# First group norm tile by tile, with its products in a new order and later query weights split behind the start, on 8 cores

## The edit

- The first norm works tile by tile. Each tile's statistics are taken as its halves of x land, and the load of the key, value and query weights is cut into tiles between those of x. The mean's matmul takes the four partial means as they are and the reduction to one follows it; the squared deviation moves from VectorE to ScalarE; the constant and the factor of the variance come from two more matrices and one more matmul, so that two small VectorE operations go, in the second norm too.
- The first products are put in another order, high parts ahead of low parts, with other numbers of warm-up matmuls around the small matmuls.
- Unit 1 is now the second half of the first pair, so that it uses weights that are there. The query weights of the other pairs are scaled on GpSimd, rounded on ScalarE and their low parts made on GpSimd, one pair in the head and two during the steps, in place of eight operations of ScalarE and VectorE in the head. The core weights are split later.
- The output weights are loaded by pair into the place of the query weights, and the first factor into that of the core weights.

```diff
-    MSUM_AT = {(13, 1): 0, (14, 1): 1}
...
-    CORE_WEIGHTS_AT = {(0, 3): 0, (1, 1): 1, (1, 3): 2}
+    CORE_WEIGHTS_AT = {(2, 3): 0, (3, 0): 1, (3, 3): 2}
+    QUERY_WEIGHTS_SCALED_AT, QUERY_WEIGHTS_HIGH_AT, QUERY_WEIGHTS_LOW_AT = (
+        {(0, 2): 1, (1, 0): 2}, {(0, 3): 1, (1, 1): 2}, {(1, 0): 1, (1, 3): 2})
+    UNIT_ORDER = [(0, 0), (0, 1)] + [(p, 0) for p in range(1, PAIRS)] + [(p, 1) for p in range(1, PAIRS)]
...
-    WARM_BEFORE_MEAN, WARM_BEFORE_VARIANCE, WARM_BEFORE_PRODUCTS = (12, 4), 4, 2
+    WARM_FIRST, WARM_BESIDE_NORM = 12, (2, 3, 2, 2, 2, 2, 1)
...
-        wq_raw = pf[:].rearrange("p a b -> p (a b)")[:, 0:(PAIRS - 1) * C].rearrange(
-            "p (q t n) -> p q t n", q=PAIRS - 1, t=CT)
+        wq_raw = wo_raw[:, 0:PAIRS - 1, :].rearrange("p q (t n) -> p q t n", t=CT)
...
-        centred = osum[:, 0, :]
+        centred = [osum[:, c % 2, :] for c in range(CT)]
...
-        n1, n2 = Norm("n1", [(0, 2), (2, 4)]), Norm("n2", [(0, 1), (1, 2), (2, 3), (3, 4)])
...
+        n1, n2 = Norm("n1", [(0, 1), (1, 2), (2, 3), (3, 4)]), Norm("n2", [(0, 1), (1, 2), (2, 3), (3, 4)])
...
-        head = [("tile", 1, 0)] + [("max", 0, n) for n in range(3)] + [("tile", 1, 1), ("max", 0, 3), ("tile", 1, 2)]
-        head += [("max", 0, 4), ("max", 0, 5), ("tile", 1, 3), ("max", 0, 6), ("tile", 2, 0), ("max", 0, 7)]
-        head += [("turn values",)] + [("tile", 2, c) for c in range(1, CT)] + [("max", 1, 0), ("max", 1, 1)]
+        head = [("tile", 1, c) for c in range(2)] + [("max", 0, n) for n in range(3)]
+        head += [("tile", 1, c) for c in range(2, CT)]
+        head += [("max", 0, n) for n in range(3, 6)] + [("tile", 2, 0), ("max", 0, 6), ("max", 0, 7), ("tile", 2, 1)]
+        head += [("turn values",), ("tile", 2, 2), ("tile", 2, 3), ("max", 1, 0), ("max", 1, 1)]
...
+        def norm_columns(norm, b, bank):
+            first = b * PARTS if norm is n1 else 0
+            return bank[:, first:first + PARTS]
...
         @block.sync
         def _(sp):
             def load_x(c):
-                sp.dma_start(x1[:, c, :].rearrange("p (o n) -> p o n", o=1),
-                             x[0:1, c * P:(c + 1) * P].rearrange("o p h w -> p o (h w)")).then_inc(x_loaded[c], 16)
-            for c in range(CT):
-                load_x(c)
-            sp.dma_start(kvq_raw, kvq_w).then_inc(kvq_loaded, 16)
+                tile = x[0:1, c * P:(c + 1) * P].rearrange("o p h w -> p o (h w)")
+                for j in range(HALVES):
+                    sp.dma_start(x1[:, c, half(j)].rearrange("p (o n) -> p o n", o=1), tile[:, :, half(j)]
+                                 ).then_inc(x_loaded[c][j], 16)
+            def load_weights(c):
+                sp.dma_start(kvq_raw[:, c, :], kvq_w[:, c, :]).then_inc(kvq_loaded[c], 16)
+            def load_out_weights(p):
+                sp.dma_start(wo_raw[:, p, :], out_w[:, p, :]).then_inc(wo_loaded[p], 16)
+            load_x(0)
+            load_x(1)
+            load_weights(0)
+            load_x(2)
+            load_weights(1)
+            load_x(3)
+            load_weights(2)
+            load_weights(3)
             sp.dma_start(wq_raw, query_w).then_inc(wq_loaded, 16)
             sp.dma_start(last_raw, last_w).then_inc(last_loaded, 16)
             sp.dma_start(core_raw[:].rearrange("p t n -> p (t n)"), core_w).then_inc(core_loaded, 16)
-            sp.dma_start(wo_raw[:], out_w).then_inc(wo_loaded, 16)
-            sp.dma_start(first_raw[:], first_w).then_inc(first_loaded, 16)
             sp.dma_start(bias_col[:], bias_w).then_inc(bias_loaded, 16)
+            load_out_weights(PAIRS - 1)
             def max_to_row(s):
                 sp.wait_ge(max_done, s + 1)
                         sp.wait_ge(v_lo, 1)
                     sp.dma_start(rbc[0:64, r, :], bounce[r:r + 1, :].to_broadcast([64, HALF])
...
+                if s in (2, 4, 6):
+                    sp.wait_ge(wq_lo, PAIRS - 1)
+                    load_out_weights(s // 2 - 1)
+                if s == 8:
+                    sp.wait_ge(core_lo, len(CORE_WEIGHTS_AT))
+                    sp.dma_start(first_raw, first_w).then_inc(first_loaded, 16)
...
             def inverse_deviation(norm, b):
                 t = norm.batches[b]
-                pool.wait_ge(norm.var_kept, b + 1)
-                pool.tensor_tensor(norm.rstd[:, t], norm.gvar[:, t], neg_half[:, t], ALU.pow
+                pool.wait_ge(norm.vsum_done, b + 1)
+                pool.tensor_tensor(norm.rstd[:, t], norm.vsum[:, t], neg_half[:, t], ALU.pow
                                    ).then_inc(norm.rstd_done, 1)
             def centre(norm, c, dst):
...
+            def query_weights_scaled(q):
+                pool.tensor_tensor(wq_raw[:, q], wq_raw[:, q], n1.rstd[:].rearrange("p (t n) -> p t n", n=1).to_broadcast(
+                    [P, CT, P]), ALU.mult).then_inc(wq_scaled, 1)
+            def query_weights_low(q):
+                pool.wait_ge(wq_hi, q + 1)
+                pool.tensor_tensor(wql[:, q], wq_raw[:, q], wqh[:, q].bitcast(F32), ALU.subtract).then_inc(wq_lo, 1)
...
-            centre(n1, 0, centred)
-            inverse_deviation(n1, 0)
-            centred_low(n1, 0, centred)
-            centre(n1, 1, centred)
-            centred_low(n1, 1, centred)
-            inverse_deviation(n1, 1)
-            centre(n1, 2, centred)
-            centred_low(n1, 2, centred)
-            centre(n1, 3, centred)
-            centred_low(n1, 3, centred)
+            for c in range(2):
+                centre(n1, c, centred[c])
+                inverse_deviation(n1, c)
+                centred_low(n1, c, centred[c])
+            centre(n1, 2, centred[2])
+            inverse_deviation(n1, 2)
+            centre(n1, 3, centred[3])
+            inverse_deviation(n1, 3)
+            centred_low(n1, 2, centred[2])
+            centred_low(n1, 3, centred[3])
+            pool.wait_ge(wq_loaded, 16)
+            pool.wait_ge(n1.rstd_done, CT)
+            query_weights_scaled(0)
+            pool.wait_ge(wq_scaled, 1)
             pool.wait_ge(k_hi, 2)
             pool.wait_ge(kv_kept, 1)
             pool.tensor_tensor(ka[KD:P, half(1)], kv_full[0:KD, half(1)], ka[0:KD, half(1)].bitcast(F32),
                                ALU.subtract).then_inc(k_lo_pool, 1)
+            pool.wait_ge(k_lo_pool, 1)
+            query_weights_low(0)
             pool.wait_ge(q_hi, 1)
             pool.wait_ge(q_kept, 1)
...
+                    query_weights_scaled(QUERY_WEIGHTS_SCALED_AT[step])
+                if step in QUERY_WEIGHTS_LOW_AT:
+                    query_weights_low(QUERY_WEIGHTS_LOW_AT[step])
                 if step in OUT_WEIGHTS_AT:
...
+            act.wait_ge(consts_ready, 3)
+            act.activation(avg_var[:], neg_avg[:], ACT.Copy, scale=-float(PARTS) / N).then_inc(avg_ready, 1)
+            act.activation(avg_all[:], neg_avg[:], ACT.Copy, scale=-1.0).then_inc(avg_ready, 1)
+            def spread(norm, c):
+                act.wait_ge(norm.mean_kept, c + 1)
+                act.activation(norm.spread[:, c, :], norm.stats[:, c, :, 1], ACT.Square, bias=norm.neg_mean[:, c:c + 1]
+                               ).then_inc(norm.spread_done, 1)
+            def query_weights_high(q):
+                act.wait_ge(wq_scaled, q + 1)
+                hi(wqh[:, q], wq_raw[:, q], wq_hi)
+            spread(n1, 0)
             centred_high(n1, 0)
-            centred_high(n1, 1, (0,))
-            first_weights_high(0)
-            centred_high(n1, 1, (1,))
-            first_weights_high(1)
-            centred_high(n1, 2)
-            centred_high(n1, 3)
-            first_weights_high(2)
-            first_weights_high(3)
-            act.wait_ge(wq_loaded, 16)
-            for c in range(CT):
-                act.activation(wqh[:, :, c, :], wq_raw[:, :, c, :], ACT.Copy, scale=n1.rstd[:, c:c + 1]
-                               ).then_inc(wq_hi, 1)
+            for c in range(1, CT):
+                spread(n1, c)
+                if c < CT - 1:
+                    first_weights_high(c - 1)
+                centred_high(n1, c, (0,))
+                if c == CT - 1:
+                    first_weights_high(c - 1)
+                centred_high(n1, c, (1,))
+            first_weights_high(CT - 1)
...
+            query_weights_high(0)
...
-                    if g == 0:
-                        act.wait_ge(wq_lo, CT)
...
+                    if (s, k) in QUERY_WEIGHTS_HIGH_AT:
+                        query_weights_high(QUERY_WEIGHTS_HIGH_AT[s, k])
...
-                pe.wait_ge(norm.msum_done, b + 1)
-                pe.matmul(bank[:, 0:t.stop - t.start], neg_avg[:], norm.msum[:, t], start=True, stop=True
+                pe.wait_ge(norm.stat_done, t.stop * HALVES)
+                pe.matmul(norm_columns(norm, b, bank), neg_avg[:], norm.stats[:, t, :, 1], start=True, stop=True
                           ).then_inc(norm.mean_made, 1)
             def variance_within(norm, b, bank):
                 t = norm.batches[b]
```

(212 more changed lines are left out.)

13 lines of the change are left out of this document (5 added, 8 removed).

## What the kernel has to compute

```python
# gn: group norm over 32 groups of 16 channels; x is (8, 512, 32, 32), 1024 pixels are the tokens
rx = gn(x).reshape(B, C, -1).transpose(0, 2, 1)
q = jnp.einsum('bnd,hkd->bnhk', rx, query_proj)             # 8 heads of 64
k = jnp.einsum('bmd,dk->bmk', rx, key_proj)                 # one key head
attn = jax.nn.softmax(jnp.einsum('bnhk,bmk->bnhm', q, k), axis=-1)
v = jnp.einsum('bmd,dv->bmv', rx, value_proj)
o = jnp.einsum('bnhm,bmv->bnhv', attn, v)
x = x + jnp.einsum('bnhv,dhv->bnd', o, out_proj).reshape(x.shape)
# second layer: first_factor 512->128, core 3x3 128->128, last_factor 128->512
weight = jnp.einsum('pqhw,op,qi->oihw', core_tensor, last_factor, first_factor)
out = x + conv3x3(gn(x), weight) + bias
```

## Where the time went without the edit

| what | us |
|---|---|
| time, median of 3 runs | 294.61 (294.46 to 294.75) |
| time of the profiled execution | 292.71 |
| its span, slowest core (core 4) | 290.9 |
| spans of the eight cores | 288.2 to 290.9 |
| busy in the span: TensorE, VectorE, ScalarE, GpSimd | 280.0, 212.8, 170.3, 155.4 |
| mean granted TensorE clock, core 4 | 0.982 |

### One profiled run, no edit

How to read it: one execution, slowest core, us unless ns; L and a number is a source line. 1 busy time by engine, 2 the same in 40 slices (tenths; PEclk the granted TensorE clock), 3 DMA queues, 4 the chain that set the end, 5 groups by cost and what they waited for, 6 DMA issues and landing times.

```text
span 290.9 us, 3698 instructions; the slowest of 8 cores (288.2 to 290.9 us)
## 1 busy us (share of the span) xinstructions
PE 280.0 (96%) x1225; PEld 228.9 (79%) x1225; DVE 212.8 (73%) x345; ACT 170.3 (59%) x208; POOL 155.4 (53%) x136
## 2 busy tenths in 40 slices
PE   7799999999999999999999999999999999989994
PEld 5577877878888888888888878888888888767893
DVE  1887899898768868985995887578766959575053
ACT  1484576676857767776775767555544884124001
POOL 5394357776625575772866566284343798041001
PEclk9759999999999999999999999999999999999999
DMA  6990130022004005002310400220000000000034
GB/s 166 305 296 0 32 80 0 3 67 62 19 25 104 18 1 127 3 19 54 74 21 2 126 1 21 70 59 21 0 1 18 1 20 0 0 0 3 0 146 145
DMA packets 14371, 15.35 MB, mean 53 GB/s; under 512 B 7952, under 2 KB 8976, under 8 KB 14224
## 3 DMA queue, kind: packets, MB, share of 16 engines
q1 hardware_dynamic: 14080, 14.85, 19.3%
q10 hardware_dynamic: 272, 0.26, 0.3%
HBM read 7.41 MB, written 2.13 MB: 33 GB/s over the span
## 4 chain that ended last, share of the span: by engine, by line
PE 87%; DVE 7%; DMA 3%; issue 1%; ACT 1%; SPq 0%; DVEq 0%
PE ring L762 10%; PE st L773 10%; PE st L780 10%; PE ob L799 9%; PE ob L795 9%; PE ob L796 9%; PE ring L277 4%; PE ring L278 4%; PE ring L279 4%; DMA x<-x 2%; DVE pl L1031 2%; PE st L831 2%; DVE nmax L1106 1%; PE st L277 1%; PE st L1016 1%; PE st L278 1%
## 5 line engine op out<-in xcount | busy, mean ns | idle before, releaser
L506 POOL TENSOR_TENSOR pl<-pf,ph 128x512 fp32r<-128x512 f32 x64 | 84.9, 1330 | 71.4 <-ACT ph L638 69.3
L1106 DVE TENSOR_REDUCE nmax<-ring 128x1 f32<-128x512 f32 x120 | 80.0, 683 | 19.0 <-PE ring L762 17.6
L638 ACT ACTIVATE ph<-st 128x1024 fp32r<-128x1024 f32 x64 | 65.6, 1025 | 35.9 <-PE ob L799 35.9
L635 ACT ACTIVATE pf<-st 128x1024 f32<-128x1024 f32 x64 | 65.8, 1028 | 19.5 <-PE st L780 13.1
L1031 DVE TENSOR_TENSOR pl<-pf,ph 128x512 fp32r<-128x512 f32 x64 | 69.6, 1089 | 0.7 <-ACT ph L638 0.3
L773 PE MATMUL st<-qa,ka 128*128 128x512 f32 x128 | 51.0, 398 | 0.0
L780 PE MATMUL st<-qb,kb 65*128 65x512 f32 x128 | 50.9, 397 | 0.0
L799 PE MATMUL ob<-pl,v 128*128 128x512 f32 x128 | 50.4, 394 | 0.4 <-DVE pl L1031 0.4
L795 PE MATMUL ob<-ph,v 128*128 128x512 f32 x128 | 50.6, 395 | 0.0
L796 PE MATMUL ob<-ph,v 128*128 128x512 f32 x128 | 50.2, 392 | 0.0
L762 PE MATMUL ring<-ka,qa 128*128 128x512 f32 x120 | 48.8, 410 | 1.2 <-DVE nmax L1106 1.2
(11 more groups left out here) (198 smaller groups left out, 384.1 us busy)
## 6 DMA issues: line engine op xcount, KB each, us to landing
qa<-qs SPq DMA_DIRECT2D x28, 128.0 KB, 2.9
x<-x SPq DMA_DIRECT2D x4, 512.0 KB, 7.1
qb<-qs SPq DMA_DIRECT2D x14, 128.0 KB, 2.5
rbc<-bounce SPq DMA_DIRECT2D x14, 128.0 KB, 3.4
out<-x SPq DMA_DIRECT2D x7, 256.0 KB, 2.2
wo_raw<-out_w SPq DMA_DIRECT2D x1, 1024.0 KB, 15.8
pf<-query_w SPq DMA_DIRECT2D x1, 768.0 KB, 12.5
core_raw<-core_w SPq DMA_DIRECT2D x1, 576.0 KB, 13.7
```

What stands on the lines that cost most here:

```text
L506: pool.tensor_tensor(pl[:, g % 2, cols], pf[:, g % 2, cols], ph[:, g % 2, cols].bitcast(F32), ALU.subtract).then_inc(low_pool, 1)
L635: act.activation(pf[:, g % 2, :], scores, ACT.Exp).then_inc(exp_full, 1)
L638: act.activation(ph[:, g % 2, :], scores, ACT.Exp).then_inc(exp_hi, 1)
L1106: dve.tensor_reduce(nmax2[:, t, j:j + 1], ring_bank(item), AX.X, ALU.max, negate=True).then_inc(max_read, 1)
```

## Timing with the edit

Faster: a run takes 1.1% less time than it did.

The changed kernel takes 0.9894 of the time before (95% interval 0.985 to 0.9939), 291.4 us where 290.0 us was forecast. Run a second time, with ten executions beside thirteen of the kernel before, it took 0.9923 (0.989 to 0.9956). So it is faster, by 2.3 to 3.1 us in place of 4.6 us; the plain medians of the second run, 293.54 and 291.76 us, are 1.8 us apart. The first ratio goes by two of its four executions (292.60 and 289.53 us), as the other two (293.94 and 294.87 us, each long by single cores) count as slow, so the second run is the firmer measure.

A forecast was written before the change was run, and what follows sets the result against it. The first 28 us were taken as bound by TensorE's wait for the first norm, then low-clock products. The start loses 5 us, less 0.8 us for VectorE, plus 0.4 us in the last norm: 290.0 us, within 287.6 to 292.9 us.

The forecast's parts named there:

- the clock was low through the products of the kernel before, and would rise: First 28 us: granted clock still 0.50 at 18 to 20 us; products 0.43 us each low, 0.23 us high.
- the chain ahead of the first maximum was TensorE's: Start of the kernel before: products start at 15.57 us and the chain runs through them to 27.44 us.
- the work that leaves VectorE: Splits of later units' weights go to GpSimd, behind the maxima, where it has idle time; no size given.
- high-part products start near 10 us: First norm: one tile's statistics end near 6.9 us, high-part products start near 10 us instead of 15.57 us.
- the fourth tile's low weights come at 18.5 us and the first maximum at 22.5 us: End of the start: last low weights near 18.5 instead of 21.77 us, first maximum near 22.5 instead of 27.5 us.
- 0.8 us are lost up to 44 us, and 0.4 us won in the last norm: After the start: 0.8 us off the gain for VectorE pacing the maxima, 0.4 us added for dropped last-norm steps.
- The way to the other side: Clock low until 21 us or falling again, second unit and values held up: 295.5 us; slower had chance 0.08.

## Afterwards

### Why the prediction was right in direction and range, and too large

**The outcome and its main cause.** The change was forecast to save 4.6 us, nearly all of it ahead of the first row maximum, and saved 2.3 to 3.1 us; in the profiled executions the first maximum came 1.8 to 2.5 us earlier in the median of the cores. Two things make it, and it needs both. One is that VectorE no longer makes 3.6 us of low parts of query weights ahead of the first maximum: with those put back alone, the changed kernel took 0.9992 of the time before. The other is that TensorE's clock stays high: with the warm-up matmuls beside the norm taken away alone, it took 1.0019 of it. The clock without the rest, by more warm-ups in the kernel before, gave 0.996.

**What stays open.** Neither the tile by tile norm nor the new order of the products was run by itself, nor was the kernel before with a high clock and without the query weights on VectorE. That the norm brings the first product forward by 3 us is read from the traces. A row of the kernel before with more warm-ups, on core 4 with a high clock, allows an estimate:

```profile
24.98 0.86 PE L762 MATMUL st<-ka,qa 128*128 128x512 f32 x2 [0.34 <-DVE ka L1031]
```

TensorE waits only 0.34 us for VectorE there. By estimate from this row, taking the 3.51 us off VectorE as well would bring this core's first maximum to 24.6 us, since TensorE's own queue ends then; the second run of the changed kernel has it at 23.3 to 24.2 us on cores with a high clock. So the norm and the order may be worth 0.4 to 1.4 us of the start, and the rest would come of the clock and of VectorE.

**That the clock was low through the products of the kernel before, and would rise.** That it would rise was right; that it was low through the products holds for core 4 best. All eight cores had a low stretch of 3.4 to 10.2 us from 9 to 11 us on, but the products start at 14.4 to 16.5 us. Of the time from the first product to the first maximum, 10.9 to 12.0 us, the low stretch covered 5.5 us on core 4, 2.4 to 3.5 us on six cores and next to nothing on core 5; of the changed kernel's eight, three had one of 3.4 us in the first profiled execution and one in the second. A product of 512 columns starts every 0.43 us at the low level and every 0.23 us at the high one.

**That the chain ahead of the first maximum was TensorE's.** This is the step of the mechanism that failed. It was read from core 4, the slowest, and holds for two cores of eight (3 and 4). On the six others, core 2 with 10.2 us of low clock among them, the last wait ahead of the first maximum runs through VectorE's low parts of the query weights; on five of these the chain passes TensorE's first products at 0.43 us each further back, at 14 to 18 us, so the low clock has a part there. On core 5, whose clock was low for 3.4 us only, the chain of waits reads:

```profile
19.33 1.51 DVE kvql L1075
20.84 3.62 DVE wql L1154 x4
...
24.49 0.42 DVE qa L1158
24.91 0.61 DVE ka L1031
...
25.56 0.87 PE st L762 x2
```

So two limits stood close together. The first maximum is at 27.5 us on core 4, by TensorE at the low level, and at 25.6 us on core 5, by VectorE. Of this distance x makes 0.9 us, as the fourth tile's statistics start at 11.62 us on core 4 and at 10.68 us on core 5; by this reading the clock makes the other 1.0 us. A forecast that only raises the clock finds the second limit. The prediction named the work that leaves VectorE and gave it no price, yet with a high clock and that work in place no core of the kernel before had its first maximum ahead of 24.98 us.

**That high-part products start near 10 us.** They started at 10.9 to 12.6 us. The first tile's statistics were early enough: on core 5 they end at 5.78 us. But TensorE takes its queue in order, and the first mean stands behind twelve warm-ups that end at 7.28 us. ScalarE's queue holds the next wait: the reciprocal is there at 9.56 us, but ScalarE first takes the second tile's squared deviation, which waits for that tile's mean at 10.29 us, and has the high weights of the first tile ready at 11.04 us. TensorE comes to the products 0.8 us later, behind the second tile's variance and more warm-ups. With the warm-ups beside the norm taken away the products started at 10.3 to 11.4 us, still behind these weights.

**That the fourth tile's low weights come at 18.5 us and the first maximum at 22.5 us.** This is the term that was mis-sized. The low weights ended at 20.97 us on core 5, 2.5 us later. Of this 1.9 us lie ahead of the fourth tile's statistics, which were priced from 12 us, as VectorE takes the fourth tile's statistics at 13.86 us behind the third tile's mean, which TensorE makes behind the first products. The maximum started at 23.3 to 24.8 us on cores with a high clock. From first product to first maximum it is 12.4 us on every such core, with TensorE busy all the time:

```profile
11.71:24.12 12.41, 12.41 (x62) 9.91 (x61) 8.59 (x16) 7.43 (x16) 10.27 (x11) 1.00 0.56 189
```

(core 1 of the changed kernel; TensorE is the first engine.) In the kernel before with more warm-ups and a high clock it was 10.6 to 11.0 us, on core 0 from 14.57 to 25.18 us. The new order puts six products of the second unit ahead of the maximum instead of three, three warm-ups and the small matmuls of two tiles between the products, so of 3 us of an earlier start a good 1 us remained against the same clock. Taking 0.8 us from VectorE just ahead of the maximum moved it by 0.15 us, so TensorE's queue ends there nearly as late.

**That 0.8 us are lost up to 44 us, and 0.4 us won in the last norm.** Neither is in the traces as a sum. The median from first maximum to the end went from 263.3 to 263.1 us. Behind the last step the end became shorter by about 0.3 us (42.8 to 42.5 us; 42.3 us in the first run), but the variances of two tiles within the steps have one matmul more and take 0.23 us longer each, and one place in the eleventh group of steps takes 0.3 us longer, from a cause that stays open. Steps 0 to 7 became shorter by 0.57 us and steps 8 to 15 longer by 0.56 us; that fits the core weights, which are split later, and was not tested. Up to the first outputs 0.2 us were won and not 0.8 us lost (14.1 us behind the maximum instead of 14.3 us).

**The slowest core.** The sum was made for one core, as if all moved alike. The cores moved by 2.6 us in the median, from 289.6 to 287.0 us, and the slowest of an execution by 1.8 us, from 291.7 to 289.9 us: 14 of 72 cores have a mean clock under 0.9955, with a median span of 289.7 us against 286.8 us for the others. In the two profiled executions each of the four low stretches in the start has a rest of TensorE just ahead of it, and on core 0 of the first 1 us of this rest hangs on which engine began 0.1 us sooner. Timeline of core 0:

```profile
9.48 1.27 POOL L472 TENSOR_TENSOR xl<-osum,xh 128x512 fp32r<-128x512 f32 x1
9.53 1.77 DVE L1186 SCALAR_TENSOR_TENSOR xl<-x,n_gm,xh 128x512 fp32r<-128x512 f32 x1
```

Timeline of core 5, the other way round:

```profile
9.43 0.73 DVE L1186 SCALAR_TENSOR_TENSOR xl<-x,n_gm,xh 128x512 fp32r<-128x512 f32 x1
9.52 1.78 POOL L472 TENSOR_TENSOR xl<-osum,xh 128x512 fp32r<-128x512 f32 x1
```

Whichever of VectorE and GpSimd begins second takes 1.77 or 1.78 us. On core 0 that is VectorE, whose next step is the second tile's mean; it came at 11.22 us instead of 10.13 us, TensorE rested (busy 1.38 of 2 us at 10 to 12 us), and the clock was at 0.62 in the 2 us behind it. The Trainium skill, SBUF — State Buffer, in "Who interferes with whom", has it that "Issue order, not op shape, decides who blocks"; the two pairs of rows agree, with 0.73 and 1.77 us for one and the same VectorE operation. This order is neither needed nor enough for a fall: core 3 had VectorE held for 1.82 us and TensorE busy 1.31 of 2 us at 10 to 12 us, and its clock stayed high, while cores 2 and 7 had VectorE go first, at 0.73 us, and fell. With five more warm-ups, which cover such a rest, no core of the profiled execution had a low stretch.

**The way to the other side** was a clock that stays low together with a late second unit, at 295.5 us. It came in part: single cores had the low stretch, at 2.2 us each. GpSimd's new work held nothing up as it stands; with the scaling moved behind the keys the next unit's weights came late, and the first outputs with them, by 1.3 us.

### What to carry to other kernels

Where a chain of waits is read on the slowest core with a low clock, read it again on every other core: here six of eight ran through another engine, and that is the limit that a higher clock will meet. When work is brought forward on TensorE, add up what its queue holds between the new start and the goal; and look for the last operand to be ready, on whichever engine makes it: a reciprocal at 9.56 us gave weights at 11.04 us, since another tile's step stood ahead in ScalarE's queue. On eight cores price the slowest: here one core in five with a loss of 2 to 3 us gave back about a third of what the median core won.

### What the runs showed of the hardware

- On core 5 the first twelve warm-up matmuls of the changed kernel took 5.49 us, 0.46 us each, in windows whose granted clock reads 1.00; five of them from 8.71 us took 1.27 us, 0.25 us each. So the recorded level is not that of the array before about 7 us. The Trainium skill, TensorE: Matmul & The Clock Gate, in "Seeing it yourself", warns that the trace's clock events can be unreliable; these rows agree, and the durations decide.
- Cores with the same program and nearly the same times parted: without the warm-ups beside the norm five had a low stretch of 3.4 us and three one of 13.7 us. From the first product to the first maximum the five took 13.1 to 13.4 us and the three 17.5 us, where a high clock gives 12.4 us.
- Waits for a transfer of 2 KB in the steps held single cores for 3 to 5 us, in both kernels and on other cores: 4.81 us on core 1 and 4.19 us on core 2 of the kernel before, 3.84 and 4.09 us on core 0 of the changed one, the slowest of its execution. So the slowest core of an execution is in part a matter of such waits, and not of the change alone.
